# One more bf16 product of 512 columns per pair of edge tiles in the first layer of a four-layer graph network

**Trace summary.** The page is one execution under the profiler, slowest core; times in us unless marked ns, Lnnn a source line. Parts: engine busy times, 40 slices in busy tenths (PEclk is TensorE's granted clock), DMA queues, the critical chain, the costliest instruction groups (busy, mean ns, idle before and its releaser), DMA issues. The chain is left out here.

```text
span 4865.2 us, 126450 instructions
## 1 busy us (share of the span) xinstructions
PE 3550.7 (73%) x30677; PEld 2914.0 (60%) x30678; DVE 3459.2 (71%) x11649; ACT 1303.2 (27%) x6391; POOL 3161.6 (65%) x3325
## 2 busy tenths in 40 slices
PE   0477104999995787853999699987999478886686
PEld 0111003777764555533999599986999357775675
DVE  9999203555544766667999799989999667676676
ACT  0000002333322433321222222222222122221564
POOL 2877774777631777742777577775777277775564
PEclk9999655555556555556999799998999655555787
DMA  5122222232220111121111211121111255555232
GB/s 165 37 46 44 46 44 54 76 75 74 73 36 24 51 50 51 50 25 47 51 51 51 46 51 51 51 49 48 52 51 51 36 145 152 154 153 112 85 95 71
DMA packets 314993, 325.54 MB, mean 67 GB/s; under 512 B 120186, under 2 KB 262437, under 8 KB 314799
## 3 DMA queue, kind: packets, MB, share of 16 engines
q0 software_dynamic: 105584, 203.98, 18.1%
q1 hardware_dynamic: 209340, 120.76, 8.8%
HBM read 252.62 MB, written 71.43 MB: 67 GB/s over the span
## 5 line engine op out<-in xcount | busy, mean ns | idle before, releaser
L755 POOL DMA_INDIRECT hop_gbuf<-table,hop_slot x1122 | 1098.1, 979 | 506.0 <-issue 303.0
L755 POOL DMA_INDIRECT layer_gbuf<-table,layer_slot x880 | 866.1, 984 | 494.2 <-issue 262.8
L952 PE MATMUL PS<-held,hop_nodes 125*128 125x128 bf16 x14850 | 929.6, 220 | 21.3 <-DVE hop_nodes L1133 21.3
L1195 DVE TENSOR_TENSOR acc<-PS,acc 125x129 f32 (+3 forms) x2640 | 650.1, 285 | 399.5 <-PE PS L1025 218.2
L952 PEld LDWEIGHTS PS<-held,hop_nodes 125*128 125x128 bf16 x14850 | 882.8, 98 | 31.5 <-DVE hop_nodes L1133 22.5
L311 POOL DMA_INDIRECT dst_rows<-places_rowbuf,places_placebuf x425 | 540.4, 1272 | 221.2 <-issue 219.7
L755 POOL DMA_INDIRECT scores_gbuf<-tab_kv,scores_slot x440 | 430.5, 978 | 231.2 <-issue 122.9
L1025 PE MATMUL PS<-layer_hm,layer_S 128*125 128x130 f32 (+1 forms) x1760 | 532.3, 457 | 36.9 <-DVE acc L1195 25.8
L842 ACT COPY hop_lt<-PS 96x256 bf16<-96x256 bf16 x660 | 243.4, 369 | 1063.2 <-PE PS L969 1030.6
L1025 PE MATMUL PS<-hop_hm,hop_S 128*125 128x129 f32 x2640 | 452.6, 295 | 73.6 <-DVE acc L1195 65.3
L1133 DVE TENSOR_SCALAR hop_nodes<-lines,node_id 125x384 bf16 (+1 forms) x1650 | 468.8, 336 | 32.6 <-DMA lines<-ends_line 20.7
(11 more groups left out here) (347 smaller groups left out, 6488.8 us busy)
## 6 DMA issues: line engine op xcount, KB each, us to landing
edge_v<-scores_gbuf SPq DMA_DIRECT2D x220, 128.0 KB, 2.6
attend_gbuf<-edge_v SPq DMA_DIRECT2D x220, 128.0 KB
hop_gbuf<-table,hop_slot POOLq DMA_INDIRECT x1122
dst_rows<-places_zeros SPq DMA_DIRECT2D x1, 14960.0 KB, 52.2
layer_rows<-dst_rows SPq DMA_DIRECT2D x220, 68.0 KB, 1.9
layer_gbuf<-table,layer_slot POOLq DMA_INDIRECT x880
scores_gbuf<-tab_kv,scores_slot POOLq DMA_INDIRECT x440
places_rowbuf<-in_edge_attr_dram SPq DMA_DIRECT2D x25, 281.2 KB
```

Source lines behind the costliest of these rows:

```text
L755: pool.indirect_dma_start(out=gbuf[:, p, k, :], out_offset=None, in_=table, in_offset=bass.IndirectOffsetOnAxis(ap=slot[:, p, k:k + 1], ax ...
L952: last = nc.tensor.matmul(local_at[:, b * P:(b + 1) * P], nodes[:, p, i, b * P:(b + 1) * P], held3[:, w0 + i, c, :], start=False, stop=(w0 ...
L1195: v.tensor_tensor(a, summed_at(p, WIDTH)[:, k, :], a, ALU.add).then_inc(added, 1)
```

**Old kernel.**

| what | value |
|---|---|
| time, median of three runs | 4862.52 us (4859.08 to 4873.5) |
| profiled execution, its own time | 4866.92 us |
| profiled execution, span | 4865.2 us |
| TensorE: matmul busy | 3550.7 us (73%) |
| VectorE busy | 3459.2 us (71%) |
| GpSimd busy | 3161.6 us (65%) |
| ScalarE busy | 1303.2 us (27%) |
| granted TensorE clock, mean | 0.723 |
| first layer's pass over the edges | about 812 to 1417 us of the span |

**Computes.**

```python
# first layer: x is the normalised h, edge_pe is edge_attr_64 (53125 x 64)
src, dst = (edge_index[0], edge_index[1])
msg_in = jnp.concatenate([x[src], edge_pe], axis=-1)
h = jax.nn.relu(msg_in @ W1 + b1)
messages = h @ W2 + b2
aggregated = jax.ops.segment_sum(messages, dst, num_segments=x.shape[0])
upd_in = jnp.concatenate([x, aggregated], axis=-1)
u = jax.nn.relu(upd_in @ U1 + c1)
return u @ U2 + c2
```

**Change tried.** In the first layer's pass, after the two products of `mix`, TensorE makes one product of `ones_b` (128x128, bf16) with a new tile `steady` (128x512, bf16, all ones) into PSUM bank 6. Nothing reads that bank in this pass, and no semaphore is raised by the product. VectorE sets `steady` once at the start of the pass, and the counts of the waits there are raised to match.

```diff
                 if kind == "mlp":
                     rows = sb("rows", [P, PARTS, PART, ROW])
                     rows_in = [sem(f"rows_in{p}") for p in range(PARTS)]
+                    steady = sb("steady", [P, 512], BF16)
...
                         if kind == "gcn":
                             pe.wait_ge(pairs_made, 2)
+                        if kind == "mlp":
+                            pe.wait_ge(cleared, 1)
...
                             last.then_inc(mixed, 1)
+                            if kind == "mlp":
+                                nc.tensor.matmul(bank(6, P, 512), ones_b[:, :], steady[:, :], start=True, stop=True)
...
                             if kind == "mlp":
+                                v.memset(steady[:, :], 1.0).then_inc(cleared, 1)
                                 v.memset(hm[:, :, :, D + 1:D + 2], 1.0).then_inc(cleared, 1)
                             else:
                                 dve.sem_inc(cleared, 1)
                             v.memset(acc[:, :, :], 0.0).then_inc(cleared, 1)
                             dve.sem_inc(added, 4)
-                            dve.wait_ge(cleared, 2)
+                            dve.wait_ge(cleared, 3 if kind == "mlp" else 2)
```

**Predicted.** TensorE at clock 0.50 was taken to bound the first layer's pass, with GpSimd's gathers close behind. With the clock raised, 0.12 to 0.22 us times 220 pairs saves 26 to 48 us, taken as 35: 4828 us, range 4808 to 4942.

**Outcome.** Change in run time: -0.72%.

The kernel with the extra product takes 4829.57 us (median of four runs, 4823.88 to 4832.13), against 4861.1 us of the kernel before in the same comparison. The ratio is 0.9928, with a 95% interval of 0.9909 to 0.9947: faster by 0.7%. The profiled execution took 4832.13 us, its span is 4830.4 us against 4865.2 us.

The account below looks back on a forecast made before the run.

Parts of the forecast that it names:

- The mechanism of the forecast: First layer's pass: the added product raises TensorE's clock, TensorE falls below the gathers, they set the pace; 26 to 48 us less.
- the reason that it gave for the rise of the clock: First layer's pass would look more like the attention pass, mixed bf16 and float32, granted 0.83; the score pass stayed at 0.50.
- TensorE at the low clock sets the pace before: First layer's pass: TensorE busy for all of 1000 to 1200 us at clock 0.50, 2.72 us per pair.
- The added product raises the clock for a good part of the pass: First layer's pass: held likelier than not that the clock rises from 0.50 for a good part; faster overall given 0.57.
- the gathers set the pace, at 2.5 to 2.6 us per pair: First layer's pass, clock up: TensorE falls below GpSimd's gathers; 0.12 to 0.22 us times 220, 26 to 48 us less.
- 35 us less, 4828 us: Whole kernel: 35 us taken from the 26 to 48 us gain, as gathers sometimes wait for indices; predicted 4828 us.
- The sum behind it: First layer's pass: 0.12 to 0.22 us saved per pair times 220 pairs, 26 to 48 us less.
- If the clock stayed low: First layer's pass at 0.50: extra product paid in full, 77 to 92 us more, about 4945 us; slower given 0.36.
- the 0.35 us: First layer's pass at 0.50: low end of the product's 0.35 to 0.42 us per pair, allowing for hidden weight load.

**Why the prediction was right.**

The cause of the 0.7% is the clock of TensorE. The extra product of 512 bf16 columns took the first layer's pass over the edges from a granted clock of 0.50 (1.2 GHz) to a mean of 0.76 (parts of it at 2.4 GHz; both read from 1000 to 1200 us). TensorE had set the pace at 2.72 us per pair of tiles; with the clock up its work on a pair takes less time than GpSimd's two gathers, and a pair takes 2.56 us. 0.156 us times 219 steps is 34.1 us, of 34.8 us by which the span became shorter. The mechanism of the forecast came true; the reason that it gave for the rise of the clock does not hold, and that part was luck.

- *TensorE at the low clock sets the pace before.* Right. It was busy for 200.00 us of 200 at 0.50, and with half of the gathers taken from the kernel before it took 4868.08 us against 4863.71 us, no change (ratio 1.0002, 0.9993 to 1.0012).
- *The added product raises the clock for a good part of the pass.* Right in the outcome, and it was the uncertain step. Two variants show that it was not just more work. With a float32 product of 128 columns in its place, which took no less time, the clock stayed at 0.50 and the kernel took 4963.02 us; with 128 bf16 columns instead of 512 it stayed at 0.50 and the kernel took 4875.47 us.
- *The reason given: the attention pass mixes bf16 products with float32 ones and was granted 0.83, the score pass stayed at 0.50, and with the added product this pass comes to look more like the attention pass.* This does not hold. The score pass mixes the two types as well, 194 bf16 products of 128 columns in 250 us, and so does the second layer's pass over the edges, at a mean clock of 0.51; and 128 bf16 columns per pair left the clock of the first layer's pass where it was. So the mix does not tell the passes apart, and nothing that the forecast named pointed to 512 columns: that they were enough was luck. The trace of before held a nearer sign, which the forecast did not use: a stage of long 16-bit products (440 columns, f16) at a mean clock of 0.96, though TensorE was busy for only 87 of 122 us. The rows are these: a group of the score pass (4000 to 4250 us), a group of the second layer's pass (1700 to 1900 us) and its stretch, and the stretch of the long products:

```profile
L971 PE MATMUL PS<-ident_b,scores_Sb 128*125 128x128 bf16 x194 | 43.9, 330 | 3.0 <-DVE scores_Sb L1118 3.0
...
L981 PE MATMUL PS<-lane_diag,ones_b 128*128 128x128 bf16 x154 | 40.4, 312 | 0.0
...
1700.00:1900.00 200.00, 160.48 (x772) 112.36 (x771) 138.63 (x617) 79.57 (x462) 153.08 (x155) 0.51 0.20 51
...
243.00:365.00 122.00, 87.03 (x309) 18.38 (x310) 119.73 (x481) 3.20 (x20) 97.06 (x82) 0.96 0.23 46
```

- *Then the gathers set the pace, at 2.5 to 2.6 us per pair.* Right: 158 gathers in 200 us, 2.53 us per pair, and TensorE now waits for the additions behind them. With half of the gathers taken from the changed kernel the time fell to 4642.24 us, at 1.66 us per pair and a clock of 1.00 from 830 to 1180 us. So the change uncovers far more speed in TensorE than the kernel can use: about 0.9 us per pair lies behind the gathers.
- *35 us less, 4828 us.* Measured: 4829.57 us. The sum behind it gave 26 to 48 us, so that the forecast came this close is in part chance.
- *If the clock stayed low: 77 to 92 us more, about 4945 us (the stated range ended just below that, at 4942 us).* The term was mis-sized, though it did not come to pass. At the low clock a step of TensorE, its work from one pair to the next, grew from 2.73 us to 2.99 us with the product: 0.26 us, and not the 0.35 to 0.42 us that were counted (no row stood behind the 0.35 us). Paid on all 220 pairs that is 57 us, about 4920 us by this estimate. The next product does start 0.40 us after the product of 512 columns (1213.72 to 1214.12), close to the forecast; but its group of four records then takes 1.07 us instead of 1.23 us. Its weight loads (PEld) now begin together with the extra product, where before the first of them began only with its own product. Of before:

```profile
1201.75 0.92 PEld L1025 LDWEIGHTS PS<-layer_hm,layer_S 128*125 128x125 f32 x4 [0.22 <-issue]
1201.75 1.23 PE L1025 MATMUL PS<-layer_hm,layer_S 128*125 128x130 f32 x4
```

Of after, at the low clock too:

```profile
1200.86 0.61 PE L1016 MATMUL PS<-layer_steady,ones_b 128*128 128x512 bf16 x1
1200.86 1.17 PEld L1030 LDWEIGHTS PS<-layer_hm,layer_S 128*125 128x125 f32 x4
```

The two starts that give the step of before are these (`mix` to the next `mix`):

```profile
1200.60 1.22 PE L994 MATMUL PS<-W1b,layer_lt 64*128 64x128 f32 x4
...
1203.33 1.22 PE L994 MATMUL PS<-W1b,layer_lt 64*128 64x128 f32 x4
```

The Trainium skill, in "TensorE: Matmul & The Clock Gate", section "What's actually happening", says that "the default state is throttled, and activity releases the throttle", and that the gate goes by how busy TensorE has been recently. The changed kernel agrees: the clock rose at about 1217 us after steps without a gap and fell at about 1231 us after waits of 0.84 and 1.44 us. The kernel before does not agree with a plain reading of it: 200.00 busy us of 200 by the profile, and a clock of 0.50 all the while. The measurement decides here: busy time in the profile does not say that the clock will rise.

What stays open: whether it is the type, the number of columns or the values of the product that count. A float32 product of 512 columns was not tried. The trace of the kernel before shows that the float32 type alone does not hold the clock down. In the product over nodes ahead of the second layer TensorE runs float32 products of 125 and 128 columns and nothing else, and the same ten products first take 2.50 us and then 1.36 us; the granted clock goes from 0.50 to 1.00 at 1536 us. Why the first layer's pass, without any gap, stays at 0.50 is not shown.

```profile
1532.69 2.50 PE L631 MATMUL PS<-gWs,rows_hT 128*125 128x128 f32 x10 [0.77 <-ACT rows_hT L616]
...
1537.00 1.36 PE L631 MATMUL PS<-gWs,rows_hT 128*125 128x128 f32 x10 [0.77 <-ACT rows_hT L616]
```

**What to carry to other kernels.**

Where TensorE limits a stage, read the granted clock of that stage beside its busy share: 100% busy at 0.50 means that the engine may have twice the speed in reserve, and an unused product can be worth its cost. Its size has to be tried, since 128 columns cost 12 us here and 512 gained 32 us; and the gain ends at the next limit, so price that first (the gathers' 2.53 us per pair left 0.16 of a possible 1.06 us).

**What the runs showed of the hardware.**

- TensorE was busy without a gap for nearly all of a pass of about 600 us on float32 products with a granted clock of 0.50, and one more float32 product of 128 columns per pair (3.16 us of TensorE's time per pair instead of 2.73 us) left it there. One bf16 product of 512 columns per pair brought stretches at 1.00, and 350 us on end at 1.00 where half of the gathers were left out and TensorE hardly waited. In another stage of the same kernel float32 products alone went from 0.50 to 1.00.
- Nearly all of TensorE's work on a pair followed the clock: 2.99 us at 1.2 GHz, 1.62 us at 2.4 GHz, the same instructions.
- A bf16 product put between two groups of float32 products cost less than the time from its start to the next product's: at the low clock 128 columns took 0.08 us and lengthened TensorE's work on a pair by 0.03 us, 512 columns took 0.40 us and lengthened it by 0.26 us.
